# Shared expert of chunk 5: from the second joint to behind the last row tile

### What is the reference?

```python
def _L0_ffn_ref(x, gate_w, W1, b1, W2, b2, sW1, sb1, sW2, sb2):
    ...
    h = jax.nn.gelu(jnp.einsum('th,ehf->tef', x_flat, W1) + b1[None], approximate=False)
    y = jnp.einsum('tef,efh->teh', h, W2) + b2[None]
    out = jnp.einsum('teh,te->th', y, combine)
    sh = jax.nn.gelu(x_flat @ sW1 + sb1, approximate=False)     # the shared expert
    out = out + sh @ sW2 + sb2
    return out.reshape(B, S, H)
x = L0_attn_dense
x = x + _layernorm(_L0_attn_ref(_layernorm(x, axis=-1), ...), axis=-1)
x = x + _layernorm(_L0_ffn_ref(_layernorm(x, axis=-1), ...), axis=-1)
```

### What was edited?

The shared expert of chunk 5 is taken out of the second joint and put behind the last tile, ahead of those of chunks 6 and 7. Its sum, norm, residual and store, which stood beside tiles T3 + 18 to T3 + 22, move there too. No instruction is added or left out.

```diff
--- before.py
+++ after.py
@@ -384,7 +384,8 @@
 
         CHUNK_PART = [p for p in range(NP) for _ in chunks_of(p)]
         T1, T2, T3 = TILE0[1:NP]
-        JOINTS = {T1 - 1: (1, 2), T2 - 1: (3, 4, 5)}
+        JOINTS = {T1 - 1: (1, 2), T2 - 1: (3, 4)}
+        LATE = range(CHUNK0[NP] - 3, CHUNK0[NP])
         step_at("skip", (0, 2), (T1 - 1, 3), (T1 - 1, 4), (T1 + 8, 5), (T2 + 1, 6), (T2 + 2, 7))
         step_at("gate", (8, 3), (9, 4), (T1 + 2, 5))
         step_at("weigh", (9, 3), (9, 4), (T1 + 3, 5), (T2 - 1, 6), (T2 - 1, 7))
@@ -399,7 +400,7 @@
         route_at(1, (6, 7, 8))
         route_at(2, (T1 + 13, T1 + 14, T1 + 15))
         route_at(3, (T2 + 8, T2 + 9, T2 + 10))
-        for c, n in enumerate((T1 + 17, T2 + 16, T2 + 20, T3 + 10, T3 + 14, T3 + 18)):
+        for c, n in enumerate((T1 + 17, T2 + 16, T2 + 20, T3 + 10, T3 + 14)):
             result_at(c, n)
 
         def downs_at(n):
@@ -431,7 +432,7 @@
                 for c in JOINTS[n] if n in JOINTS else beside2["shared"][n]:
                     ups += [("hs", c * FC + f) for f in range(FC)]
                     downs.append(("sh", c))
-        for c in range(CHUNK0[NP] - 2, CHUNK0[NP]):
+        for c in LATE:
             ups += [("hs", c * FC + f) for f in range(FC)]
             downs.append(("sh", c))
         up_turn = {u: i for i, u in enumerate(ups)}
@@ -928,11 +929,9 @@
                     gate(7)
                     shared_gelu(4)
                     shared_copy(3)
-                    shared_gelu(5)
                     shared_copy(4)
                     mix_norm(6)
                     mix_norm(7)
-                    shared_copy(5)
                 else:
                     beside_tiles(n)
                 if n in JOINTS:
@@ -941,15 +940,19 @@
             for n in range(NTOT - 1, NTOT + LAG):
                 for g in results_at(n):
                     store_pair(g)
-            c = CHUNK0[NP] - 2
+            c = LATE[0]
             shared_gelu(c)
             shared_copy(c)
             shared_gelu(c + 1)
             last_norm(c)
             shared_copy(c + 1)
             out_store(c)
+            shared_gelu(c + 2)
             last_norm(c + 1)
+            shared_copy(c + 2)
             out_store(c + 1)
+            last_norm(c + 2)
+            out_store(c + 2)
 
         @block.vector
         def _(dve):
@@ -1867,14 +1870,12 @@
                     shared_up(3)
                     shared_up(4)
                     shared_down(3)
-                    shared_up(5)
                     shared_down(4)
-                    shared_down(5)
                 elif n < NTOT:
                     beside_tiles(n)
                 for g in turned_at(n):
                     pair_transpose(g)
-            for c in range(CHUNK0[NP] - 2, CHUNK0[NP]):
+            for c in LATE:
                 shared_up(c)
                 shared_down(c)
 
```

### Where does the old version spend its time?

One profiled execution on the slowest core, in us unless ns is written; L12 is line 12 of the kernel. 1 busy time (PEld: TensorE's weight loads), 2 busy tenths in 40 slices (PEclk: granted clock), 3 DMA queues, 4 the chain that ended last, 5 costly groups with the idle time before them and its releaser, 6 DMA issues.

```text
span 608.5 us, 13017 instructions
## 1 busy us (share of the span) xinstructions
PE 476.4 (78%) x4432; PEld 399.7 (66%) x4432; DVE 338.6 (56%) x1358; ACT 245.1 (40%) x668; POOL 213.3 (35%) x235
## 2 busy tenths in 40 slices
PE   2589899894964976207798989788999899998970
PEld 2476667353864966204698679786589898997740
DVE  4884821405895693665856445656436373257434
ACT  1424432253110200142356546536555466556522
POOL 3000000006777777104106322057317640275171
PEclk9968999995886986556798989979999899998995
DMA  9590000051000000603355426525227587795121
GB/s 253 143 287 22 1 1 0 1 241 36 3 3 2 4 3 3 174 2 100 116 161 153 125 62 197 168 90 163 79 68 218 177 246 207 213 255 148 53 52 47
DMA packets 75777, 65.04 MB, mean 107 GB/s; under 512 B 10161, under 2 KB 60602, under 8 KB 75714
## 3 DMA queue, kind: packets, MB, share of 16 engines
q1 hardware_dynamic: 52290, 47.64, 26.7%
q0 software_dynamic: 6656, 8.44, 5.0%
q10 hardware_dynamic: 16768, 8.13, 4.5%
HBM read 41.63 MB, written 22.55 MB: 105 GB/s over the span
## 4 chain that ended last, share of the span: by engine, by line
PE 51%; DVE 30%; issue 6%; ACT 5%; POOL 3%; DMA 2%; SPq 1%; POOLq 0%; ACTq 0%; DVEq 0%
PE PS L1816 9%; PE PS L1827 8%; DVE oht L1142 4%; PE PS L1788 4%; POOL yg L633 3%; PE PS L1799 3%; DVE onehot L1162 3%; PE PS L1700 2%; PE PS L1653 2%; PE PS L1571 2%; PE PS L1523 2%; DVE sh L1350 2%; DVE st L1210 2%; PE PS L1703 2%; ACT fin L867 1%
## 5 line engine op out<-in xcount | busy, mean ns | idle before, releaser
L857 ACT ACTIVATE gT<-PS,biasT 128x128 f32<-128x128 f32 x368 | 103.9, 368 | 69.2 <-PE PS L1816 69.2
L605 POOL DMA_INDIRECT gathered<-scores,idx x80 | 81.2, 1014 | 115.7 <-DMA scores<-dstage 91.7
L1816 PE MATMUL PS<-xsT,w1t 128*128 128x128 f32 x736 | 105.4, 290 | 15.2 <-issue 7.8
L1816 PEld LDWEIGHTS PS<-xsT,w1t 128*128 128x128 f32 x736 | 95.9, 204 | 19.0 <-issue 18.8
L621 POOL DMA_INDIRECT sorted<-X,pos_i x64 | 64.9, 1015 | 105.4 <-DVE pos_i L1313 86.4
L1827 PE MATMUL PS<-w,gT 128*128 x736 | 99.8, 281 | 0.5 <-ACT gT L857 0.5
L633 POOL DMA_INDIRECT yg<-result,pos_i x64 | 61.2, 957 | 107.5 <-issue 57.4
L1827 PEld LDWEIGHTS PS<-w,gT 128*128 128x128 f32 x736 | 92.6, 198 | 0.8 <-issue 0.7
L1340 DVE COPY yt<-PS 128x256 f32<-128x256 f32 (+1 forms) x48 | 19.7, 411 | 69.8 <-PE PS L1827 67.7
L1700 PE MATMUL PS<-qkp,oht 128*128 128x32 bf16 x1152 | 37.1, 179 | 0.0
L1700 PEld LDWEIGHTS PS<-qkp,oht 128*128 128x128 bf16 x1152 | 34.4, 98 | 1.9
(11 more groups left out here) (276 smaller groups left out, 737.4 us busy)
## 6 DMA issues: line engine op xcount, KB each, us to landing
w1t<-in_L_ffn_W_dram SPq DMA_DIRECT2D x92, 256.0 KB, 3.3
xs<-sorted SPq DMA_DIRECT2D x44, 128.0 KB
result<-yt ACTq DMA_DIRECT2D x44, 128.0 KB, 2.3
scores<-dstage SPq DMA_DIRECT2D x8, 512.0 KB, 2.6
sorted<-zeros SPq DMA_DIRECT2D x2, 1472.0 KB, 12.8
x<-in_L_attn_dense_dram SPq DMA_DIRECT2D x4, 512.0 KB, 6.5
w<-in_L_ffn_W_dram SPq DMA_DIRECT2D x8, 256.0 KB
out_dram<-fin ACTq DMA_DIRECT2D x8, 256.0 KB, 3.0
```

Source lines behind the costliest of these rows:

```text
L605: pool.indirect_dma_start(gathered[:, j:j + 1], None, table, bass.IndirectOffsetOnAxis(ap=idx[:, j:j + 1], axis=0))\
L857: i = act.activation(gT[:, n % 3, f, :], PS[:, up_bank("tile", n), f * P:(f + 1) * P], ACT.Gelu, bias=biasT[:, f, n:n + 1])
L1816: m = pe.matmul(PS[:, up_bank("tile", n), f * P:(f + 1) * P], w1t[:, n % WS, f * P:(f + 1) * P], xsT[:, g % 2, n - PAIRS[g][0], :], start= ...
```

### What were the times without the change?

| | before |
|---|---|
| median of 3 runs | 612.22 us |
| profiled execution, its own time | 610.22 us |
| its span | 608.5 us |
| TensorE (PE) busy | 476.4 us, 78% |
| VectorE (DVE) busy | 338.6 us, 56% |
| ScalarE (ACT) busy | 245.1 us, 40% |
| GpSimd (POOL) busy | 213.3 us, 35% |
| mean granted TensorE clock | 0.879 of full speed |

### What was expected?

The prediction took TensorE as the limit around the change, with almost no idle time in the second joint. Its terms, -8.7 + 1.5 + 2.1 - 0.5 = -5.6 us, gave 606.6 us from 612.22, range 603.5 to 611.0 us.

### What happened to the run time?

Run time went down by 1.2%.

| | before | after |
|---|---|---|
| median of the first comparison (4 runs each) | 612.39 us | 604.31 us |
| median of a second comparison on one chip (17 and 6 runs) | 610.9 us | 603.95 us |
| ratio, first comparison | | 0.988, 95% interval 0.9837 to 0.9923 |
| ratio, second comparison | | 0.9886, 95% interval 0.9862 to 0.9909 |
| profiled execution: its own time, span | 610.22, 608.5 us | 608.17, 606.4 us |

The change makes the kernel 7 us faster (1.14% of 610.9; the interval is 5.6 to 8.4 us). The first profiled execution of the kernel after was its slowest (608.17 us; its other four took 603.0 to 604.6), so the two spans differ by 2.1 us only. The instruction counts are the same.

A forecast was written before the change was run, and what follows sets the result against it.

The forecast's parts named there:

- The joint gives 8.7 us: Second joint: chunk 5's products on TensorE lie wholly on the path, and taking them out saves 8.7 us.
- ScalarE's norms of chunks 6 and 7 give back 1.5 us: Before the third part's first GELU: 3.19 us of norms, hidden so far, come half onto the path, +1.5 us.
- The tail grows by 2.1 us: Tail: VectorE's passes over chunks 5 and 6 make chunk 7's begin 2.1 us later than at 597.07 us.
- The way to the other side that was feared: Tail: chunks 5, 6, 7 queue for nearly a whole 8.85 us pass, norms cost 3.19 us; near 614 us; slower: 0.07.
- The last tiles gain 0.5 us: Last tiles: chunk 5's pass leaves, where it held up copies of TensorE's inputs a little, -0.5 us.

### Why was the prediction right, and which of its terms was mis-sized?

The forecast was 606.6 us (603.5 to 611.0), 5.6 us under the kernel before; measured were 604.31 and, in a second comparison, 603.95 us, 7.0 us under it with an interval of 5.6 to 8.4 us. The main cause is shown: TensorE is the limit in the second joint, chunk 5's products took 8.5 us of its time there, and in the tail TensorE had slack to take them. With matmuls of the same shapes and count put back into the joint and all else of the change kept, the kernel took 611.48 us, 1.0001 of before: the whole gain gone. What else the change does about cancels out: the tail is 2.0 us longer, and the last tiles are 1.1 to 2.1 us shorter.

- **The joint gives 8.7 us.** It went from 27.97 to 19.47 us, so 8.5 us. The operands of the next part were ready early enough: TensorE goes on behind chunk 4's product with 0.35 us of idle time.
- **ScalarE's norms of chunks 6 and 7 give back 1.5 us.** These 3.19 us had been hidden behind chunk 5's product. In the kernel after TensorE waits 1.64 us for a GELU where it waited 0.19 us, and the tile products behind the joint take 97.49 us in place of 95.98, 1.5 us more. With the two norms put ahead of chunk 4's copy, where ScalarE was idle for 4.24 us, the wait is 0.20 us again, the first tiles behind the joint take 10.77 us in place of 12.25, and the kernel took 601.81 us. The mechanism was forecast; that half of the 3.19 us would show was set and not worked out, so that this size came out is in part luck.
- **The tail grows by 2.1 us, since the last gather left 7.8 us of slack and VectorE's pass over one chunk takes 8.85 us.** It grew from 36.17 to 38.15 us, 2.0 us. Chunk 7's sum no longer waits for its gather but for its own product's copy, which ends 0.1 us behind VectorE's pass over chunk 6; the forecast had this pass last by 0.7 us. The product came later than was reckoned because TensorE stood still for 0.55 us within chunk 7's first products, for a GELU that ScalarE began (586.94 us) only behind chunk 5's store, which needs VectorE's residual (done at 586.14 us). TensorE's share was tested by itself: a chunk's products added to the tail of the kernel before (8.5 us) made it 1.56 us slower by the medians (1.0 to 3.9 us by the interval). VectorE's share likewise: the result of chunk 5 alone moved into that tail made it 0.48 us longer in the trace, and chunk 7's sum still waited for its gather. The way to the other side that was feared, a tail that pays nearly a whole pass, needs the three passes to be the limit from the start; they are not, because chunk 5's pass begins as soon as its product is copied, 9 us behind the last tile.
- **The last tiles gain 0.5 us.** This is the mis-sized term: chunk 5's result costs TensorE 1.1 to 2.1 us there. From the product of tile T3 + 20 to the first product of the tail it takes 8.23 us in the kernel before and 9.23 us in the kernel before with a chunk's products added to the tail. In the six traces without chunk 5's result beside the tiles it takes 7.14 or 7.15 us. TensorE in the kernel before, then in the one with the products added, then in the kernel after:

```profile
564.10 1.06 PE L1816 MATMUL PS<-xsT,w1t 128*128 128x128 f32 x8
...
570.31 2.19 PE L1827 MATMUL PS<-w,gT 128*128 x16 [0.51 <-ACT gT L857]
572.33 3.85 PE L1788 MATMUL PS<-xT,w1s 128*128 128x512 f32 x8
```

```profile
563.27 1.06 PE L1826 MATMUL PS<-xsT,w1t 128*128 128x128 f32 x8
...
567.95 1.13 PE L1826 MATMUL PS<-xsT,w1t 128*128 128x128 f32 x8 [0.95 <-issue]
568.92 1.06 PE L1837 MATMUL PS<-w,gT 128*128 x8
570.48 2.19 PE L1837 MATMUL PS<-w,gT 128*128 x16 [0.51 <-ACT gT L857]
572.50 3.60 PE L1806 MATMUL PS<-xT,w1s 128*128 128x512 f32 x8
```

```profile
561.10 1.06 PE L1819 MATMUL PS<-xsT,w1t 128*128 128x128 f32 x8
...
565.57 2.84 PE L1830 MATMUL PS<-w,gT 128*128 x24
568.25 3.85 PE L1791 MATMUL PS<-xT,w1s 128*128 128x512 f32 x8
```

The forecast named the first of two waits and put half a microsecond on it without a working: VectorE's last copy of TensorE's inputs stands behind chunk 5's sum and norm (0.95 us in the second trace, 0.1 us in the first). It left out the other one: on ScalarE the GELUs of the last tiles stand behind chunk 5's norm (0.51 us in both).

With -8.5 + 1.5 + 2.0 us and a gain of 1.1 to 2.1 us the sum is -6.1 to -7.1 us, beside the measured -7.0 (-8.4 to -5.6). The times of the runs agree with this size, though roughly. With the joint's products put back and all else of the change kept, the kernel took what it took before (0.9981 to 1.0022), with a tail 2.0 us longer and a joint 0.2 us shorter, so the last tiles gained about 1.8 us (0.5 to 3.0). With the result of chunk 5 alone moved, the ratio was 0.9985 (0.9964 to 1.0007) and the tail 0.5 us longer, so they gained about 1.4 us (0.1 to 2.7).

The whole of the last 9 tile products shows this less clearly: 26.09 and 25.28 us with chunk 5's result, 26.24, 24.70, 23.50, 23.30, 22.91 and 22.77 us without, 25.7 against 23.9 us in the mean. It also holds stalls that the change doesn't touch.

These stalls are the spread of this stretch. In VectorE's program the copy of the inputs of tiles T3 + 14 and T3 + 15 stands behind the sum and norm of chunk 3, which wait for the gather of chunk 3. The copy for tiles T3 + 18 and on stands likewise behind chunk 4's result: there TensorE stood still for 2.55 us in the trace of the kernel before, for 1.92, 1.56, 1.14 and 0.98 us in four others, and 0.4 us or less in three. This is the kernel after in its slowest profiled execution (timeline, all engines):

```profile
539.81 2.33 DVE L1353 SCALAR_TENSOR_TENSOR sh<-yg,shares,sh 128x128 f32<-128x128 f32 x8 [4.43 <-DMA yg<-result,pos_i]
...
546.30 0.42 DVE L1336 COPY xsT<-PS 128x256 f32<-128x256 f32 x1
```

The gather landed at 539.8 us, the copy of the next pair could only follow at 546.30, and TensorE stood still for 4.43 us, from 542.4 to 546.8 us. In the second trace of the same kernel this stall is 2.39 us, in the others 1.1 to 2.1 us. A part of the difference lies ahead of the gather: in this execution GpSimd began it, once the last stores of the part before had landed, 16.5 us before TensorE's transposition at 542.0 us, and in the seven other traces 18.0 to 18.6 us before the same transposition. Why those stores landed later was not tested.

### What carries over to other kernels?

Put work that no one waits for soon where its engine has slack: find the stretch in which the last wait is for another engine or a DMA (here 7.8 us in the tail), and fill it up to about that size. Before taking work out of a stretch, ask what was hidden behind it on the other engines; here 3.19 us of norms came to light, and moving them into an idle time of ScalarE hid them again. When a profile is off from the median, cut both traces at the same marks: here 2.8 us of the difference lay in front of anything that the change touches.

### What did the runs show of the hardware?

A stall costs more than its length when the clock falls behind it. Windows view of the kernel after, around its stall of 4.43 us (columns as in the first line; PEclk is the granted clock, 1.00 is 2.4 GHz and 0.50 is 1.2 GHz):

```profile
core 0: us, PE busy (x) PEld busy (x) DVE busy (x) ACT busy (x) POOL busy (x), PEclk, DMA share, GB/s
542.00:547.00 5.00, 0.57 (x5) 0.37 (x4) 4.48 (x25) 0.58 (x2) 3.78 (x5) 0.85 0.63 189
547.00:552.00 5.00, 5.00 (x24) 5.00 (x25) 3.88 (x15) 3.11 (x11) 3.78 (x5) 0.50 0.49 132
552.00:557.00 5.00, 5.00 (x46) 5.00 (x45) 3.53 (x21) 2.95 (x10) 2.77 (x3) 0.97 0.46 135
```

For about 5 us behind the stall TensorE ran at 1.2 GHz, with 24 matmul instructions in 5 us in place of the 46 of the next 5 us. That is a loss of some 2.4 us on top of the 4.43, an estimate from these two counts. The Trainium skill, TensorE: Matmul & The Clock Gate, Part 1: The HAM clock gate, has these two levels, 1.2 GHz when idle and 2.4 GHz when busy; the trace agrees, with 0.50 behind the stall and 0.97 in the 5 us that follow.

The fall is not the same in each execution. At the wait for the tile owners of part 3, 1.7 to 2.0 us long in every trace, a group of eight matmuls behind it takes 1.9 us (1.2 GHz) in six of the eight traces of this case and 1.06 us (2.4 GHz) in two, though the program is the same there; the two are 1.4 to 1.8 us faster over the tile products T2 to T3 + 13 than their likes. The wait was 1.74 and 1.81 us in these two and 1.71 to 1.96 us in the six, so its length alone doesn't decide it. This is a part of what spreads the runs of one kernel over some us, and a reason to trust a stretch of the trace more than a single run's time for a term of 1 to 2 us.
